# Two projection chunks opened side by side in a gated cross-attention kernel

## What was changed

Chunk 1 is now loaded and split in two halves, as chunk 0 already was; `first.0-1` are the halves of chunk 0, `first.2-3` those of chunk 1. In the queue of loads, the first half of chunk 1 stands behind context slice 1, where before the whole of chunk 1 stood ahead of it. TensorE takes units 0, 1, 8 and 9 first, then 2, 10, 3, 11, then 4 to 7 and 12 to 15, with two groups of two dummy products among them, and 16 dummies instead of 12 in front, into another bank. Of the loads of `x`, batches 1 to 3 each move behind a slab of context or behind other weights; the small vectors move back as well. VectorE takes the norm of batch 0 before the statistics of batch 1. All lists have a new order further on.

```diff
 "tensor":
-project.0-14 turn1.0 project.15 scores0.0 turn1.1 project.16 turn_probs0.0 project.17-18 pv0.0 scores0.1 project.19-21
+project.0-1 project.8-9 warm.0 project.2 project.10 project.3 warm.1 project.11 project.4-7 project.12-15 turn1.0
+scores0.0 project.16-17 turn_probs0.0 project.18-22 pv0.0 turn1.1 project.23 scores0.1 project.24-27 turn2.0
...
 "vector":
-ctxT.0 weights.1 ctxT.1-7 stats1.0-1 norm1.0 small.0 norm1.1 weights.2 project.7 scores0.0 project.15 turn_probs0.0
+ctxT.0 first.0 ctxT.1 first.2 first.1 ctxT.2-3 first.3 ctxT.4-7 stats1.0 norm1.0 weights.2 bias.0 project.7 scores0.0
...
 "scalar":
-ctxT.0 weights.1 ctxT.1-7 small.0 project.7 weights.2 turn1.0 project.15 ctx.0-1 scores0.0 turn_probs0.0 turn1.1
+ctxT.0 first.0 ctxT.1 first.2 first.1 ctxT.2-3 first.3 ctxT.4-7 project.7 weights.2 turn1.0 ctx.0 project.15 scores0.0
...
 "sync":
-ctxT.0 first.0 w.1 first.1 ctxT.1-7 small.0 x.0 bias.0 x.1 w.2 ctx.0-1 x.2 w.3 x.3 w.4 up.0 down.0 ii.0 ctx.2 w.5
-ctx.3 w.6-9 row.0-1 w.10 row.2-3 w.11 row.4 w.12-23 store.0-7
+ctxT.0 first.0 ctxT.1 first.2 first.1 ctxT.2-3 first.3 ctxT.4-7 x.0 bias.0 w.2 ctx.0 x.1 ii.0 small.0 w.3 up.0 w.4
+down.0 x.2 ctx.1 x.3 w.5-7 ctx.2-3 w.8-12 row.0 w.13 row.1 w.14-15 row.2 w.16-18 row.3 w.19-20 row.4 w.21-23 store.0-7

-WARM = 12
+WARM = 16
-            def load_first(h):
-                sp.dma_start(w_raw[:, 0, h * HALF:(h + 1) * HALF], w_chunks[0].rearrange("p (h k) m -> h p (k m)", h=NH)[h]).then_inc(w0_loaded[h], 16)
+            def load_first(n):
+                i, h = divmod(n, NH)
+                sp.dma_start(w_raw[:, i, h * HALF:(h + 1) * HALF], w_chunks[i].rearrange("p (h k) m -> h p (k m)", h=NH)[h]).then_inc(first_loaded[n], 16)
+            def upper_first(n):
+                i, h = divmod(n, NH)
+                act.wait_ge(first_loaded[n], 16)
+                nc.scalar.activation(w_hi[:, i, 4 * h:4 * h + 4, :].rearrange("p k m -> p (k m)"), w_raw[:, i, h * HALF:(h + 1) * HALF],
+                                     ACT.Copy).then_inc(first_hi[n], 1)
-            for _ in range(WARM):
-
-                nc.tensor.matmul(double[1][:, 1, 0:P], ones[:, :], ones[:, :], start=True, stop=True)
+            def warm(count):
+                for _ in range(count):
+                    nc.tensor.matmul(single[1][:, 0:P], ones[:, :], ones[:, :], start=True, stop=True)
+
+            warm(WARM)
-                if i == 0 and k % 4 == 0:
-                    pe.wait_ge(w0_hi, k // 4 + 1)
+                if i <= 1 and k % 4 == 0:
+                    pe.wait_ge(first_hi[NH * i + k // 4], 1)
+            def lower_first(n):
+                i, h = divmod(n, NH)
+                v.wait_ge(first_hi[n], 1)
+                nc.vector.tensor_tensor(w_lo[:, i, 4 * h:4 * h + 4, :].rearrange("p k m -> p (k m)"), w_raw[:, i, h * HALF:(h + 1) * HALF],
+                                        w_hi[:, i, 4 * h:4 * h + 4, :].rearrange("p k m -> p (k m)").bitcast(F32), ALU.subtract).then_inc(first_lo[n], 1)
```

More of the change, by code:

```diff
@@ L26 @@
     "tensor": """
-project.0-14 turn1.0 project.15 scores0.0 turn1.1 project.16 turn_probs0.0 project.17-18 pv0.0 scores0.1 project.19-21
[L28 to L35, removed]
+project.0-1 project.8-9 warm.0 project.2 project.10 project.3 warm.1 project.11 project.4-7 project.12-15 turn1.0
+scores0.0 project.16-17 turn_probs0.0 project.18-22 pv0.0 turn1.1 project.23 scores0.1 project.24-27 turn2.0
+project.28 low.0 project.29-30 turn_probs0.1 project.31-38 turn_low.0 project.39-42 lora.0 pv0.1 project.43-46 turn1.2
+project.47 scores0.2 turn2.1 project.48 low.1 project.49-53 turn_probs0.2 turn_low.1 project.54-55 lora.1 pv0.2
+project.56 turn1.3 project.57-62 turn2.2 project.63 low.2 project.64-68 scores0.3 project.69-74 turn_low.2
+project.75-87 lora.2 project.88-94 turn_probs0.3 project.95-98 pv0.3 project.99-117 turn2.3 project.118-119 low.3
+project.120-126 turn_low.3 project.127-128 turn3.0 project.129-133 scores1.0 project.134-136 turn_probs1.0 turn3.1
+lora.3 project.137-139 pv1.0 project.140-151 scores1.1 project.152-158 turn_probs1.1 project.159-166 pv1.1
+project.167-175 turn3.2 project.176-191 turn_u.0 turn_g.0 scores1.2 gate.0 turn_probs1.2 turn3.3 pv1.2 scores1.3 up.0
+turn_u.1 turn_probs1.3 turn_g.1 pv1.3 gate.1 turn_inter.0 down.0 up.1 turn_g.2 turn_u.2 gate.2 up.2 turn_g.3 turn_u.3
 gate.3 up.3 turn_inter.1 down.1 turn_inter.2 down.2 turn_inter.3 down.3
@@ new lines @@
+stats1.1 norm1.1 small.0 turn_probs0.0 weights.3 pv0.0 project.15 norm2.0 stats1.2 weights.4 scores0.1 project.23
+low.0 route.0 project.31 weights.5 split_up.0 turn_probs0.1 norm1.2 turn_low.0 weights.6 lora.0 pv0.1 stats1.3 norm2.1
+project.39 low.1 weights.7 scores0.2 route.1 project.47 turn_low.1 turn_probs0.2 norm1.3 lora.1 pv0.2 norm2.2
+project.55 weights.8 norm3.0 low.2 weights.9 route.2 project.63 scores0.3 weights.10 turn_low.2 weights.11 lora.2
+weights.12 turn_probs0.3 weights.13 pv0.3 weights.14 norm2.3 weights.15 norm3.1 low.3 weights.16 route.3 turn_low.3
@@ L49 @@
+weights.17 halve.0 scores1.0 norm3.2 weights.18 turn_probs1.0 lora.3 pv1.0 weights.19 scores1.1 weights.20 norm3.3
+codes.0 turn_probs1.1 weights.21 pv1.1 weights.22 scales.0 weights.23 codes.1 scales.1 scores1.2 turn_probs1.2 gate.0
+pv1.2 scores1.3 halve.1 silu.0 turn_probs1.3 scale_i.0 pv1.3 codes.2 gate.1 scales.2 down.0 codes.3 scales.3 gate.2
+silu.1-2 scale_i.1 gate.3 scale_i.2 silu.3 down.1 scale_i.3 down.2-3
 """,
     "scalar": """
-ctxT.0 weights.1 ctxT.1-7 small.0 project.7 weights.2 turn1.0 project.15 ctx.0-1 scores0.0 turn_probs0.0 turn1.1
@@ L52 @@
[L52 to L61, removed]
@@ L62 @@
-turn_u.3 scale_i.1 gate.3 turn_inter.1 scale_i.2 turn_inter.2 scale_i.3 turn_inter.3
+ctxT.0 first.0 ctxT.1 first.2 first.1 ctxT.2-3 first.3 ctxT.4-7 project.7 weights.2 turn1.0 ctx.0 project.15 scores0.0
+small.0 turn_probs0.0 weights.3 turn1.1 mean2.0 weights.4 ctx.1 turn2.0 scores0.1 project.23 split_up.0 low.0
+project.31 turn_probs0.1 weights.5 project.39 turn_low.0 weights.6 mean3.0 mean2.1 turn1.2 project.47 turn2.1
+weights.7 low.1 scores0.2 ctx.2 turn_probs0.2 turn_low.1 mean3.1 mean2.2 weights.8 project.55 turn1.3 turn2.2
@@ new lines @@
+project.63 weights.9 low.2 ctx.3 project.71 weights.10 project.79 weights.11 turn_low.2 scores0.3 project.87
+weights.12 turn_probs0.3 project.95 weights.13 mean3.2 project.103 weights.14 mean2.3 weights.15 project.111 turn2.3
+project.119 weights.16 low.3 turn_low.3 weights.17 turn3.0 project.127 scores1.0 weights.18 turn_probs1.0 turn3.1
+project.135 mean3.3 mean4.0 project.143 weights.19-20 scores1.1 norm4.0 project.151 turn_probs1.1 project.159
+weights.21-22 mean4.1 project.167 project.175 weights.23 norm4.1 turn3.2 project.183 scale_g.0 scale_u.0 project.191
@@ L63 @@
+turn_u.0 turn_g.0 scale_g.1 scores1.2 turn_probs1.2 turn3.3 gate.0 scale_u.1 mean4.2 scores1.3 turn_probs1.3 norm4.2
+turn_u.1 turn_g.1 scale_i.0 mean4.3 turn_inter.0 norm4.3 scale_g.2 scale_u.2 turn_g.2 turn_u.2 gate.1 scale_g.3 gate.2
+scale_u.3 turn_g.3 turn_u.3 scale_i.1 gate.3 turn_inter.1 scale_i.2 turn_inter.2 scale_i.3 turn_inter.3
 """,
     "gpsimd": """
-var1.0-1 ctx.0-1 var1.2 var2.0 var1.3 ctx.2 var3.0 var2.1 var3.1 ctx.3 var2.2 load_ffn.0 var2.3 load_ffn.2 var3.2-3
-load_ffn.1 var4.0 codes.0 var4.1 codes.1 gate.0 var4.2 silu.0 codes.2 var4.3 gate.1 codes.3 down.0 gate.2 silu.1-2
@@ L67 @@
-gate.3 silu.3 down.1-2
+var1.0 ctx.0 var1.1 var2.0 var1.2 ctx.1 var2.1 var1.3 ctx.2 var3.0-1 var2.2 ctx.3 var3.2 var2.3 load_ffn.0 load_ffn.2
+load_ffn.1 var3.3 var4.0 codes.0 var4.1 codes.1 gate.0 var4.2 silu.0 codes.2 var4.3 gate.1 codes.3 down.0 gate.2
+silu.1-2 gate.3 silu.3 down.1-2
 """,
     "sync": """
-ctxT.0 first.0 w.1 first.1 ctxT.1-7 small.0 x.0 bias.0 x.1 w.2 ctx.0-1 x.2 w.3 x.3 w.4 up.0 down.0 ii.0 ctx.2 w.5
-ctx.3 w.6-9 row.0-1 w.10 row.2-3 w.11 row.4 w.12-23 store.0-7
+ctxT.0 first.0 ctxT.1 first.2 first.1 ctxT.2-3 first.3 ctxT.4-7 x.0 bias.0 w.2 ctx.0 x.1 ii.0 small.0 w.3 up.0 w.4
@@ L248, in flamingo_gated_two_layers @@
         w_hi_done, w_lo_done, chunk_done = event("w_hi_done"), event("w_lo_done"), event("chunk_done")
-        w0_loaded = [sem(f"w0_half{h}_loaded") for h in range(NH)]
-        w0_hi, w0_lo = sem("w0_hi"), sem("w0_lo")
+        first_loaded = [sem(f"first{n}_loaded") for n in range(2 * NH)]
+        first_hi, first_lo = [sem(f"first{n}_hi") for n in range(2 * NH)], [sem(f"first{n}_lo") for n in range(2 * NH)]
         ctxT_loaded = [sem(f"ctxT{k}_loaded") for k in range(KD)]
@@ L300, in chunk_load @@
         def chunk_load(i):
-            return i // RAW + (i % RAW > 0)
+            return i // RAW + (i % RAW > 1)
         def run(engine, steps):
@@ L315, in load_chunk @@
                 if i >= RAW:
-                    if i == RAW:
-                        sp.wait_ge(w0_lo, NH)
+                    if i < RAW + 2:
+                        for h in range(NH):
+                            sp.wait_ge(first_lo[NH * (i - RAW) + h], 1)
                     else:
```

(38 more changed lines are left out.)

## What the kernel has to compute

```python
x = x + tanh(g_xattn[0]) * softmax(layernorm(x) @ ctx.T) @ ctx          # layer 0 attention
x = x + tanh(g_ffn[0])   * lora_mixture(layernorm(x), A, B, Wr, br)      # layer 0, routed low-rank
text = layernorm(x)                                                      # layer 1 attention
Q, K = text @ Wq.T + bq, ctx @ Wk.T + bk
x = x + tanh(g_xattn[1]) * softmax(Q @ K.T / sqrt(1024)) @ ctx
x = x + tanh(g_ffn[1])   * int8_style_swiglu(layernorm(x), w_gate, w_up, w_down)
```

## The kernel as it stood

| quantity | value |
|---|---|
| time, median of 3 runs (lowest to highest) | 199.44 us (198.38 to 199.88) |
| profiled execution: its own time / span of the core shown | 199.65 us / 197.8 us |
| TensorE products, busy | 178.2 us, 90% of the span |
| VectorE / ScalarE / GpSimd busy | 127.1 / 110.8 / 56.5 us |
| chain that ended last | PE 63%, DVE 11%, DMA 11%, ACT 6% |
| TensorE busy and mean granted clock, 0 to 6 us | 6.00 of 6.00 us, 1.00 |
| the same, 6 to 16 us | 6.29 of 10.00 us, 0.66 |
| the same, 16 to 24.7 us | 7.22 of 8.70 us, 1.00 |
| the same, 24.7 to 150 us | 124.33 of 125.30 us, 1.00 |
| the same, 150 to 198 us | 35.46 of 48.00 us, 0.97 to 1.00 |

### Its profile

The page is one execution under the profiler, slowest core; times in us unless marked ns, Lnnn a source line. Parts: engine busy times, 40 slices in busy tenths (PEclk is TensorE's granted clock), DMA queues, the critical chain, the costliest instruction groups (busy, mean ns, idle before and its releaser), DMA issues.

```text
span 197.8 us, 3019 instructions; the slowest of 8 cores (196.3 to 197.8 us)
## 1 busy us (share of the span) xinstructions
PE 178.2 (90%) x1156; PEld 149.3 (75%) x1156; DVE 127.1 (64%) x223; ACT 110.8 (56%) x193; POOL 56.5 (29%) x65
## 2 busy tenths in 40 slices
PE   7489799999999999999998999999999976787870
PEld 7258598897898888899987999999999753343330
DVE  0485599785865536378085535475677469799864
ACT  3561385855752283334267436674577887767530
POOL 2001137231200070010007003026050238858490
PEclk9958999999999999999999999999999999999998
DMA  6969998980302009999962997599000000020025
GB/s 123 319 229 258 306 339 234 286 294 13 109 19 89 0 3 235 223 203 169 248 205 99 124 220 247 85 179 298 23 2 2 3 0 0 2 106 3 0 106 212
DMA packets 12446, 27.76 MB, mean 140 GB/s; under 512 B 1680, under 2 KB 4752, under 8 KB 12432
## 3 DMA queue, kind: packets, MB, share of 16 engines
q1 hardware_dynamic: 9824, 24.43, 40.2%
q0 software_dynamic: 2608, 3.15, 12.4%
HBM read 28.62 MB, written 2.10 MB: 155 GB/s over the span
## 4 chain that ended last, share of the span: by engine, by line
PE 63%; DVE 11%; DMA 11%; ACT 6%; SPq 4%; issue 2%; POOL 1%; DVEq 0%; POOLq 0%; ACTq 0%
PE kg L646 11%; PE kg L652 11%; PE kg L649 10%; DMA xs<-in_x_dram 6%; DMA w_raw<-in_w_chunks_dram 5%; PE double L658 4%; PE single L678 4%; PE double L794 4%; PE double L752 3%; PE single L711 3%; PE double L820 2%; SPq L333 2%; DVE w_parts L842 2%; PE single L658 2%; PE double L690 1%
## 5 line engine op out<-in xcount | busy, mean ns | idle before, releaser
L842 DVE TENSOR_TENSOR w_parts<-w_raw,w_parts 128x1024 fp32r<-128x1024 f32 x23 | 28.1, 1223 | 19.8 <-ACT w_parts L486 19.8
L646 PE MATMUL kg<-kT_parts,w_parts 128*128 128x256 f32 x128 | 37.4, 292 | 0.2 <-DVE w_parts L842 0.2
L652 PE MATMUL kg<-kT_parts,w_parts 128*128 128x256 f32 x128 | 36.2, 283 | 0.0
L649 PE MATMUL kg<-kT_parts,w_parts 128*128 128x256 f32 x128 | 36.2, 283 | 0.0
L486 ACT ACTIVATE w_parts<-w_raw 128x1024 fp32r<-128x1024 f32 x23 | 24.3, 1058 | 20.9 <-PE kg L652 10.4
L646 PE MATMUL kg<-ctxT_parts,w_parts 128*128 128x512 f32 x64 | 27.4, 429 | 2.9 <-ACT ctxT_parts L467 2.9
L649 PE MATMUL kg<-ctxT_parts,w_parts 128*128 128x512 f32 x64 | 26.1, 407 | 0.8 <-DVE ctxT_parts L853 0.8
L652 PE MATMUL kg<-ctxT_parts,w_parts 128*128 128x512 f32 x64 | 25.8, 403 | 0.0
L646 PEld LDWEIGHTS kg<-kT_parts,w_parts 128*128 128x128 f32 x128 | 24.4, 191 | 1.2 <-DVE w_parts L842 0.9
L396 POOL TENSOR_SCALAR var_eps<-sq_sum 128x1 f32<-128x1 f32 x12 | 3.0, 251 | 75.9 <-ACT deviations L548 75.8
L649 PEld LDWEIGHTS kg<-kT_parts,w_parts 128*128 128x128 f32 x128 | 24.5, 191 | 0.2
(11 more groups left out here) (195 smaller groups left out, 361.7 us busy)
## 6 DMA issues: line engine op xcount, KB each, us to landing
w_raw<-in_w_chunks_dram SPq DMA_DIRECT2D x23, 512.0 KB, 8.0
ctxT_raw<-in_ctx_T_dram SPq DMA_DIRECT2D x8, 256.0 KB, 7.2
xs<-in_x_dram SPq DMA_DIRECT2D x4, 512.0 KB, 13.3
ctx_raw<-in_ctx_dram SPq DMA_DIRECT2D x4, 512.0 KB, 12.6
out_dram<-xs SPq DMA_DIRECT2D x8, 256.0 KB, 2.1
wuT<-in_w_up_T_dram POOLq DMA_DIRECT2D x1, 1024.0 KB, 18.1
wdT<-in_w_down_T_dram POOLq DMA_DIRECT2D x1, 1024.0 KB, 15.6
ctx_raw<-in_w_gate_T_dram POOLq DMA_DIRECT2D x1, 1024.0 KB, 15.8
```

What stands on the lines that cost most here:

```text
L646: nc.tensor.matmul(bank, w_hi[:, i % 2, k, :], of_hi, start=(k == 0), stop=False)
L649: nc.tensor.matmul(bank, w_hi[:, i % 2, k, :], of_lo, start=False, stop=False)
L652: ins = nc.tensor.matmul(bank, w_lo[:, i % 2, k, :], of_hi, start=False, stop=(k == KD - 1))
L842: nc.vector.tensor_tensor(w_lo[:, i % 2, :, :].rearrange("p k m -> p (k m)"), w_raw[:, i % RAW, :], w_hi[:, i % 2, :, :].rearrange("p k m ...
```

## Expected

The matmul engine was taken as all but saturated from 24.7 to 150 us; 4.4 us gained in the opening less 0.5 us for the scores left 3.9 us off 199.4, predicting 195.5 us, range 193.3 to 198.6.

## On the chip

The kernel now needs 1.2% less time.

The changed kernel takes 197.42 us (median of 14 runs), the kernel before 199.57 us beside it. The ratio is 0.9884, with a 95% interval from 0.9849 to 0.9918: faster by 2.3 us. That is in the range, and some six tenths of the 3.9 us that were forecast. Medians in us are of all runs, ratios and intervals of the fast runs alone. The profiled execution took 198.42 us, its slowest core 196.4 us.

A forecast was written before the change was run, and what follows sets the result against it.

The forecast's parts named there:

- the 3.9 us that were forecast: Whole kernel: about 4.4 us gained in the opening, less 0.5 us for the scores, passed on to the end.
- The opening: Start to first turn of x: turn near 21 us instead of 24.7, one more unit (0.7 us) done; about 4.4 us gained.
- The other half of the argument: Before the first turn of x: 1.48 us idle because batch 0's norm is queued behind batch 1's statistics; the change removes that.
- The half microsecond set aside for the scores: After the first turn of x: 0.5 us given back because the scores follow the turn without a unit between.
- The saturated middle passes the rest on to the end: 24.7 to 150 us: order changes can hardly shorten this stretch, so 3.9 us of opening gain reach the end.
- its chain of waits: 24.7 to 150 us: the chain runs through products on the all but saturated matmul engine, its few gaps about 1 us each.
- The tail's latencies stay as they were: Tail of the kernel: latencies unchanged by the new order, so no gain or loss there.
- The rival: Triple-buffered weight loads starve the matmul engine; two thirds of one exposed, 6.4 us, gives 201.9 us; chance 0.09 slower by over 1%.

## Review

### Why the prediction held, and where it missed

**The opening gained most of what was forecast.** The prediction put the first transpose of x near 21 us instead of 24.7, with one more unit of three products done by then. On the core of the profile it came at 21.36 us. But the 24.7 us were read from a late core: over the eight cores the transpose came at 22.9 to 24.9 us before, and the median went from 23.75 to 20.75 us, 3.0 us where 3.7 were forecast. Loading context slice 1 ahead of chunk 1, and taking units of both chunks, cut the longest idle time of the opening from between 1.5 and 3.8 us to at most 1.6 us over the cores, and the granted clock from 6 to 16 us, 0.62 to 0.73 over the cores before, was 1.00 on all eight. The other half of the argument counted for less: TensorE had idled 1.48 us for the norm of batch 0 on the core shown alone, and on the other seven (at most 0.06 us) its units ran up to the transpose. The half microsecond set aside for the scores was right where they start: 0.42 us later behind the transposes than the transposes alone would need, 0.25 us of it idle.

**"The saturated middle passes the rest on to the end" is the step that failed.** The main cause of the measured outcome is a wait of VectorE for a late load, which the prediction did not price. The new orders put a side step of VectorE, the halving of the row of up scales, ahead of the maximum of the second attention's first scores, and issue the row's load late, behind weight chunks that wait for buffers. The row lands up to 13.6 us after its issue; VectorE reached the halving 7.9 us after it on the worst core and stood there for 5.7 us, 3.1 us of them with the scores already computed. TensorE idled 3.2 us for want of the probabilities made from them, and its next products ran at the lower clock (mean granted 0.57 over 4 us). How late the row lands differs from core to core, and that is most of why three of the cores ended at 190.6 to 190.7 us and the slowest at 196.4 us; the kernel takes the slowest. The Trainium skill, "PSUM — Partial Sum Buffer", section "Engine vs sequencer instructions", says that VectorE's queue is strictly first in, first out; the trace agrees, since the maximum, whose scores were there by 115.8 us, ran at 119.24 us, directly after the halving.

With that one row loaded three weight chunks earlier, in exchange with another row, and nothing else touched, the wait was gone on all cores and the kernel took 0.9713 of the time before (0.9657 to 0.9769) instead of 0.9884: by that run the wait costs 1.7%, about 3.4 us. With the halving moved behind its row instead, it took 0.9788 (0.9725 to 0.9852), and no core stalled there; by that run it costs 1.0%, about 1.9 us. The two intervals overlap.

Without the wait the median core finished the projection at 145.0 us (row loaded earlier) against 149.0 us before. These 4.0 us are close to the 3.9 forecast, but in part by luck. The first transpose gained 2.8 us in that run and the extra unit 0.7 us, so 0.5 us came from the middle, from which nothing was expected. The prediction took its chain of waits to run through products; from 83.4 to 106.6 us the chain before ran through splits, a weight load and a norm, and TensorE waited for that norm, 0.75 to 1.35 us on each of the eight cores. On the core shown:

```profile
106.64 1.09 PE L658 MATMUL double<-ident,xn 128*128 128x128 f32 x8 [0.76 <-DVE xn L900]
```

With the new order this wait is gone. Against it stands a new one near 40 us, where ScalarE waits for a context slab ahead of a copy that TensorE needs: up to 1.5 us of TensorE in the changed kernel, and 2.6 us on the slowest core with the row loaded earlier.

**"The tail's latencies stay as they were" failed too, to the good.** From the last projection product to the last group of down products the kernel before took 41.9 us and the changed one 40.3 us, on stalled and unstalled cores alike; with the old orders put back in this stretch alone it was 41.85 us. The new order fills 1.6 us in which TensorE had waited for a rounding by ScalarE.

**The sum.** 4.0 us up to the end of the projection and 1.6 us in the tail make 5.6 us; the kernel with the row loaded earlier is 5.7 us faster (0.0287 of 200.03 us). The wait takes 3.4 us back, and 2.3 us are left. With the halving moved instead, the kernel is 4.2 us faster (3.0 to 5.5), though its trace gives 4.3 and 1.6 us, so the sum is good to some 1.5 us. That the measured time fell into the range is partly luck: the wait, which the prediction put at nothing, and the gain in the tail, which it put at nothing too, have opposite signs.

**The rival named the right kind of thing and the wrong load.** The prediction's way to the slower side had late weight chunks starve TensorE. Behind the opening no core of the changed kernel shows TensorE idle for a weight chunk (by more than 0.25 us); it was a load that no product reads, which reached TensorE by way of VectorE's order. Spreading the three 1 MB feed-forward loads as before, which I believed would hurry the row, left VectorE waiting up to 5.6 us and went with waits of TensorE for split weights of up to 3.1 us: 1.0067 of the time before.

**What stays open.** Why the row takes 10.3 us on one core and 13.6 us on another, and 3.9 to 4.7 us when it is issued some ten microseconds earlier, was not isolated; the three feed-forward loads start in between, and no run left them out. In the kernel before, the late row and the halving ahead of the maximum alone cost nothing that can be measured (1.0031, 0.9995 to 1.0068), since VectorE asked for it 10.5 us after its issue; the loss needs the rest of the new order as well. The share of the opening was measured in the trace; with the halving moved, the times with the new and with the old opening (0.9788 and 0.9825) have overlapping intervals. So have those with the new and the old tail (0.9788 and 0.9843).

### What to carry to other kernels

Where lists of steps are rewritten, look in each engine's list for steps that are not urgent but wait for a load, and ask what urgent step stands behind them: they belong behind the landing, or their load well ahead. A load's place in a queue whose other entries wait for buffers is a time, and it moves when the consumers move. Look at all cores before judging: here three cores showed the gain nearly whole, and the slowest showed the fault. One such wait found does not mean that it is the only one: a second, on ScalarE, was left.

### What the runs showed of the hardware

- TensorE's granted clock fell to half after single pauses of 1.96 to 3.17 us, and after shorter ones close together. In the changed kernel near 119 us, pauses of 1.45 and 1.66 us (cores 2 and 0) left the clock at 1.00 from 118 to 128 us, and after pauses of 1.96, 1.99 and 3.17 us (cores 7, 5 and 1) the mean of that stretch was 0.83, with products 0.43 us apart instead of 0.23. With the old opening in the changed kernel, core 0 idled 1.73 us, ran three products, idled 1.89 us, and the next products stood 0.43 us apart; in the kernel before, core 0 did the same after 1.48, 0.24 and 1.21 us. With the new opening, a longest pause of 1.57 us (core 7) left it at full clock.
- A row of 256 KB spread over all partitions landed in 4.3 us (the gate scales on core 1, issued at 94.8 us, while the core's DMA moved 202 GB/s) and in 10.3 to 13.6 us some ten microseconds later (the up scales; 13.6 us on core 1, at 154 GB/s), on cores that run the same program.
